# An AdaLN block: other places for the batch's products, and the second norm's sums on ScalarE

### What does this kernel compute?

```python
mod = (silu(c) @ wmod).reshape(8, 6, 1, -1)            # sa, ca, ga, sb, cb, gb
h = layernorm(x) * (1 + ca) + sa
q, k, v = split_heads(h @ w_qkv.T)                      # 16 heads of 8
a = stablemax3(q @ k.T * 8 ** -0.5)                     # x - max, then a cubic, then divided by its sum
x = x + ga * ((a @ v) @ w_out.T + b_out)
h = layernorm(x) * (1 + cb) + sb                        # the second norm
h = relu(s0 * [h, -h] @ W0) * 2
h = relu(s1 * h @ W1) * 2
x = x + gb * (s2 * h @ W2)
```

### What does the change do?

All products of a middle batch get other places; so do some at both ends. In batches 0 to 5, ScalarE takes x1 in four pieces and sums each as it copies it, GpSimd makes the mean, ScalarE sums the squares of x1 less the mean, and GpSimd makes the root; before, VectorE did this with bn_stats and bn_aggr in all batches but the last, and it still does in batch 6. The normalisation of batch 6 goes from VectorE to GpSimd. At the end, l1_3 of batch 6, the last square and the product that picks the last heads change their place.

```diff
 MAIN = [
-    ("hT", 1, [(0, "c", 4)]), ("q", 1, [(0, "d", 4)]), ("k", 1, [(1, "d", 4)]),
-    ("l1_0", -2, [(2, "c", 1), (2, "d", 1), (3, "c", 1), (3, "d", 1)]),
-    ("l1_1", -2, [(4, "c", 1), (4, "d", 1), (5, "c", 1), (5, "d", 1)]),
-    ("l1_2", -2, [(6, "c", 1), (6, "d", 1), (7, "c", 1), (7, "d", 1)]),
+    ("l1_0", -2, [(0, "c", 1), (0, "d", 1), (1, "c", 1), (1, "d", 1)]),
+    ("hT", 1, [(2, "c", 4)]), ("q", 1, [(2, "d", 4)]), ("k", 1, [(3, "c", 4)]),
+    ("l1_1", -2, [(3, "d", 1), (4, "c", 1), (4, "d", 1), (5, "c", 1)]),
+    ("l1_2", -2, [(5, "d", 1), (6, "c", 1), (6, "d", 1), (7, "c", 1)]),
+    ("v", 1, [(7, "d", 4)]),
     ("x1", -1, [(8, "c", 2), (8, "d", 2)]),
     ("l1_3", -2, [(9, "c", 1), (9, "d", 1), (10, "c", 1), (10, "d", 1)]),
-    ("v", 1, [(11, "c", 4)]),
-    ("y", -2, [(11, "d", 1), (12, "c", 1), (12, "d", 1), (13, "c", 1)]), ("h2T", -1, [(13, "d", 4)]),
+    ("y", -2, [(11, "c", 1), (11, "d", 1), (12, "c", 1), (12, "d", 1)]), ("h2T", -1, [(13, "d", 4)]),
     ("l0_0", -1, [(14, "c", 4)]), ("l0_1", -1, [(14, "d", 4)]),
     ("l0_2", -1, [(15, "c", 4)]), ("l0_3", -1, [(15, "d", 4)]),
 ]
...
-    ("l0_0", -1, [(11, "c", 4)]), ("l0_1", -1, [(12, "c", 4)]), ("l0_2", -1, [(13, "c", 4)]), ("l0_3", -1, [(14, "c", 4)]),
+    ("l0_0", -1, [(12, "b", 4)]), ("l0_1", -1, [(13, "b", 4)]), ("l0_2", -1, [(14, "b", 4)]), ("l0_3", -1, [(15, "b", 4)]),
...
-    ("l1_2", -2, [(2, "c", 4)]), ("l1_3", -2, [(4, "b", 2), (4, "c", 2)]), ("y", -2, [(5, "c", 3), (5, "d", 1)]),
+    ("l1_3", -2, [(0, "b", 3), (0, "c", 1)]), ("l1_2", -2, [(2, "c", 4)]), ("y", -2, [(5, "c", 3), (5, "d", 1)]),
...
-FILL = {(FIRST, n): ("v", 1) for n in range(13, 16)}
-FILL |= {(0, n): ("k", 2) for n in range(2, 12)} | {(0, n): ("v", 2) for n in range(12, 16)}
-FILL |= {(1, n): ("k", 3) for n in range(2, 8)} | {(1, n): ("x1", 1) for n in range(9, 12)} | {(1, 12): ("v", 3)}
+FILL = {(FIRST, n): ("v", 1) for n in range(13, 16)} | {(0, n): ("v", 1) for n in range(3)}
+FILL |= {(0, n): ("k", 2) for n in range(4, 8)} | {(0, n): ("v", 2) for n in range(8, 16)}
+FILL |= {(1, n): ("v", 2) for n in range(3)} | {(1, n): ("k", 3) for n in range(4, 8)}
+FILL |= {(1, n): ("x1", 1) for n in range(9, 14)}
...
-MAIN_AT = {"xbg": 6, "wog": 5, "den_sq": 6, "den_inv": 6, "att": 7, "st2": 9, "mv2": 10, "rs2": 11, "x1n": 11,
+MAIN_AT = {"xbg": 1, "wog": 2, "den_sq": 6, "den_inv": 6, "att": 7, "st2": 9, "mv2": 10, "mean2": 9, "sq2": 10, "rs2": 11, "x1n": 12,
            "w2g": 0, "xn": 10}
 AT = {b: MAIN_AT for b in range(FIRST, B)}
 AT[B - 1] = MAIN_AT | {"st2": 9, "mv2": 9, "rs2": 9, "x1n": 10}
-AT[B] = MAIN_AT | {"w2g": 0, "wog": 1, "xbg": 1}
+AT[B] = MAIN_AT | {"xbg": 0, "wog": 0, "w2g": 1}
...
+def on_scalar(beta):
+
+    return beta < B - 2
...
-                    product(B, "l1_3", B - 2): (SA[:, 0, :], product(B - 1, "l1_0", B - 2)),
+                    product(B, "l1_3", B - 2): (Z[:, 1, 0:S], None),
...
         def pe_tail(pe):
+            pe.wait_ge(s_xbg, B)
+            pe.wait_ge(s_taken["l1_3"], B - 1)
+            for t in range(TB):
+                nc.tensor.matmul(t_x1_banks[t // 2][:, t % 2, :], ident[:, :], xs[:, B - 1, t, :], start=(t % 2 == 0), stop=False,
+                                 skip_group_check=True)
+            pick_last(pe)
             pe.wait_ge(t_att, 1)
...
                         elif name == "x1":
-                            nc.scalar.activation(flat(xs[:, beta]), bank, ACT.Copy)\
-                                .then_inc(s_taken["x1"], 1)
+                            if on_scalar(beta):
+                                need(act, s_nm2, beta)
+                                for t in range(TB):
+                                    mm = nc.scalar.activation(xs[:, beta, t, :], bank[:, t * D:(t + 1) * D], ACT.Copy,
+                                                              accum_out=sum2[:, t:t + 1])
+                                mm.then_inc(s_taken["x1"], 1)
+                            else:
+                                nc.scalar.activation(flat(xs[:, beta]), bank, ACT.Copy).then_inc(s_taken["x1"], 1)
...
+            if at(s, "sq2", -1, b, n) and on_scalar(b - 1):
+                act.wait_ge(s_mean2, b)
+                for t in range(TB):
+                    mm = nc.scalar.activation(x1n[:, t, :], xs[:, b - 1, t, :], ACT.Square, bias=mean2[:, t:t + 1],
+                                              accum_out=sum_sq2[:, t:t + 1])
+                mm.then_inc(s_sq2, 1)
             prob_of(s - BEHIND)
...
             def norm_sums():
-                if at(s, "st2", -1, b, n):
+                if at(s, "st2", -1, b, n) and not on_scalar(b - 1):
...
-            if s == GROUPS - 1:
-                last_square(dve)
...
             if b == B and n == 0:
+                last_square(dve)
                 take_late(dve, B - 1, "l1_0")
                 take_late(dve, B - 1, "l1_1")
+                take_late(dve, B, "l1_3")
...
-            if n in (1, 2) and 0 <= b < B:
-                parts_of(b + 1, "qk"[n - 1])
-            if n in (3, 5):
-                v_in(b, 2 if n == 3 else 3)
+            if n in (3, 4) and 0 <= b < B:
+                parts_of(b + 1, "qk"[n - 3])
+            if n in (2, 5):
+                v_in(b, 2 if n == 2 else 3)
...
+            if at(s, "mean2", -1, b, n) and on_scalar(b - 1):
+                pool.wait_ge(s_taken["x1"], b)
+                need(pool, s_x1n, b - 1)
+                nc.gpsimd.tensor_scalar(mean2[:, :], sum2[:, :], -1.0 / D, 0.0, ALU.mult, ALU.add).then_inc(s_mean2, 1)
+            if at(s, "rs2", -1, b, n) and on_scalar(b - 1):
+                pool.wait_ge(s_sq2, b)
+                nc.gpsimd.tensor_scalar(rs2[:, :], sum_sq2[:, :], 1.0 / D, EPS, ALU.mult, ALU.add).then_inc(s_ve2, 1)
+                pool.wait_ge(s_ve2, b)
+                nc.gpsimd.tensor_tensor(rs2[:, :], rs2[:, :], half4, ALU.pow).then_inc(s_rs2, 1)
...
-            if at(s, "x1n", -1, b, n) and b < B - 1:
+            if at(s, "x1n", -1, b, n):
                 normalise_x1(b - 1)
...
-            if n == 3 and live(b + 1):
+            if n == (3 if b == FIRST else 5) and live(b + 1):
                 beta = b + 1
```

More of the change, by code:

```diff
@@ L210, in adaln_block @@
         st2 = sb("st2", [P, TB, 6])
+        sum2 = sb("sum2", [P, TB])
+        mean2 = sb("mean2", [P, TB])
+        sum_sq2 = sb("sum_sq2", [P, TB])
         mv2 = sb("mv2", [P, TB, 2])
@@ L329, in adaln_block @@
         s_st2 = sem("s_st2")
+        s_mean2 = sem("s_mean2")
+        s_sq2 = sem("s_sq2")
         s_mv2 = sem("s_mv2")
@@ L473, in misc_product @@
                 pe.wait_ge(s_mx, 2 * GROUPS)
+            elif first and b == B:
+                pe.wait_ge(s_cv, 2 * GROUPS)
             bank4 = bank.rearrange("p (t d) -> p t d", t=TB)
@@ L596, in with_v @@
                 mm.then_inc(s_pv, 1)
[L598 to L605, removed]
             def fill():
@@ L620, in pe_step @@
             misc("b")
-            if s == B * H - 1 + AV_BEHIND:
-                pick_last()
             scores(s + 1, 1)
@@ L638, in adaln_block, with pick_last @@
         t_y_banks = [tiles_of(Z[:, 0, 0:S]), tiles_of(Z[:, 0, S:2 * S])]
-        def pe_tail(pe):
+        def pick_last(pe):
+            pe.wait_ge(s_pick, 2)
+            pe.wait_ge(s_cv, 2 * GROUPS)
+            pe.wait_ge(s_ot, B * NQ)
+            for a in (1, 0):
+                nc.tensor.matmul(last_nd[:, a, :], pick[:, a, :], OT[:, (B * NQ - 1) % 2, :], start=True, stop=True)\
+                    .then_inc(s_picked, 1)
+        def pe_tail(pe):
+            pe.wait_ge(s_xbg, B)
[4 more added lines that the diff above has]
+            pick_last(pe)
             pe.wait_ge(t_att, 1)
             pe.wait_ge(s_wog, B)
-            pe.wait_ge(s_xbg, B)
             for t in range(TB):
[L645 to L648, removed]
+                nc.tensor.matmul(t_x1_banks[t // 2][:, t % 2, :], num[0:LAST, t * P:(t + 1) * P], woG[0:LAST, :],
+                                 start=False, stop=False, skip_group_check=True)
             pe.wait_ge(s_att, B)
@@ L1013, in norm_sums @@
                     bn.then_inc(s_st2, 1)
-                if at(s, "mv2", -1, b, n):
-                    dve.wait_ge(s_st2, b)
+                if at(s, "mv2", -1, b, n) and not on_scalar(b - 1):
+                    dve.wait_ge(s_st2, 1)
                     need(dve, s_x1n, b - 1)
@@ L1019, in norm_sums @@
                     bn.then_inc(s_mv2, 1)
[L1021 to L1030, removed]
             m = s + AHEAD
@@ L1038, in dve_step @@
             if b == B - 1:
-                norm_late()
+                norm_sums()
             cubic(s, 1)
@@ L1074, in dve_tail @@
             nc.vector.tensor_tensor(num[LAST:P], last_nd[:, 0, :], den[LAST:P], ALU.mult).then_inc(s_att, 1)
-            take_late(dve, B, "l1_3")
             dve.wait_ge(s_x1n, B - 1)
@@ L1210, in normalise_x1 @@
             def normalise_x1(beta):
+                if not on_scalar(beta):
+                    pool.wait_ge(s_mv2, 1)
```

(59 more changed lines are left out.)

### What did one profiled run look like?

One profiled execution on the slowest core, in us unless ns is written; L12 is line 12 of the kernel. 1 busy time (PEld: TensorE's weight loads), 2 busy tenths in 40 slices (PEclk: granted clock), 3 DMA queues, 4 the chain that ended last, 5 costly groups with the idle time before them and its releaser, 6 DMA issues.

```text
span 706.9 us, 9679 instructions
## 1 busy us (share of the span) xinstructions
PE 627.4 (89%) x3019; PEld 244.5 (35%) x3019; DVE 646.2 (91%) x768; ACT 598.8 (85%) x606; POOL 599.0 (85%) x390
## 2 busy tenths in 40 slices
PE   7577787877789999899989999899989999997798
PEld 5222222223222344233423333233423343334266
DVE  6899988989999999999999999999999999998943
ACT  2647877978899999999999989999999989998932
POOL 7769777897989999899989999899989989798920
PEclk9579999999999999999999999999999999999999
DMA  7514112141124222141224122241125112101001
GB/s 206 160 46 165 48 51 61 54 149 32 55 58 144 81 58 73 48 159 32 57 76 168 50 58 75 60 167 41 40 61 172 53 54 72 54 10 27 17 12 30
DMA packets 37783, 53.61 MB, mean 76 GB/s; under 512 B 11308, under 2 KB 20804, under 8 KB 37732
## 3 DMA queue, kind: packets, MB, share of 16 engines
q1 hardware_dynamic: 36766, 51.81, 24.1%
q10 hardware_dynamic: 966, 1.19, 0.6%
HBM read 29.17 MB, written 18.36 MB: 67 GB/s over the span
## 4 chain that ended last, share of the span: by engine, by line
PE 56%; DVE 17%; ACT 12%; issue 11%; POOL 2%; SPq 1%; DMA 1%; ACTq 0%; DVEq 0%; POOLq 0%
PE MB L515 13%; PE OP L593 12%; PE Z L561 9%; PE SA L576 8%; DVE cub L966 8%; DVE mx L975 7%; ACT sq L720 5%; ACT prob L734 4%; PE MB L528 3%; PE MB L505 2%; PE MB L612 2%; PE MB L486 1%; PE OP L443 1%; DVE st L1012 1%; PE MB L493 1%
## 5 line engine op out<-in xcount | busy, mean ns | idle before, releaser
L1201 POOL TENSOR_TENSOR cub<-cub 128x2048 f32<-128x2048 f32 x127 | 456.8, 3602 | 48.4 <-DVE cub L966 48.1
L720 ACT ACTIVATE sq<-Z,shift 128x1024 f32<-128x1024 f32 x256 | 282.3, 1116 | 58.5 <-PE Z L561 56.8
L966 DVE SCALAR_TENSOR_TENSOR cub<-sq,Z 128x1024 f32<-128x1024 f32 x256 | 309.8, 1211 | 13.0 <-ACT sq L720 12.2
L975 DVE TENSOR_REDUCE mx<-SA 128x2 f32<-128x1024 f32 x248 | 301.9, 1217 | 15.6 <-PE SA L576 12.2
L734 ACT ACTIVATE prob<-cub 128x2048 f32<-128x2048 f32 x128 | 244.3, 1910 | 0.4 <-PE OP L593 0.4
L576 PE MATMUL SA<-KH,QL 64*128 64x512 f32 x496 | 121.1, 485 | 33.4 <-DVE mx L975 29.3
L561 PE MATMUL Z<-QH,KH 64*128 64x512 f32 x512 | 128.8, 499 | 17.7 <-DVE cub L966 16.5
L593 PE MATMUL OP<-prob,Vq 128*16 128x512 f32 x1024 | 136.6, 607 | 0.0
L561 PEld LDWEIGHTS Z<-QH,KH 64*128 64x128 f32 x512 | 48.4, 185 | 197.6 <-DVE cub L966 121.6
L515 PE MATMUL MB<-hid,W 128*128 128x512 f32 x192 | 108.0, 645 | 0.0
L576 PEld LDWEIGHTS SA<-KH,QL 64*128 64x128 f32 x496 | 47.4, 187 | 111.1 <-DVE mx L975 89.4
(11 more groups left out here) (205 smaller groups left out, 501.6 us busy)
## 6 DMA issues: line engine op xcount, KB each, us to landing
QL<-parts_q SPq DMA_DIRECT2D x62, 128.0 KB, 2.6
KH<-parts_k SPq DMA_DIRECT2D x62, 128.0 KB, 2.7
QH<-parts_q SPq DMA_DIRECT2D x62, 128.0 KB, 2.7
parts_q<-SQ SPq DMA_DIRECT2D x28, 256.0 KB, 2.5
parts_k<-SK SPq DMA_DIRECT2D x28, 256.0 KB, 2.7
QH<-mp SPq DMA_DIRECT2D x253, 2.0 KB
nd<-OT SPq DMA_DIRECT2D x124, 32.0 KB
out<-y SPq DMA_DIRECT2D x7, 256.0 KB, 2.8
```

What stands on the lines that cost most here:

```text
L720: nc.scalar.activation(sq[:, h, :], Z[:, h, :], ACT.Square, bias=shift[:, 0:1]).then_inc(s_sq, 1)
L966: nc.vector.scalar_tensor_tensor(cub[:, m % RING, h, :], sq[:, h, :], CUB_ADD, Z[:, h, :], ALU.add, ALU.mult).then_inc(s_cv, 1)
L975: nc.vector.tensor_reduce(to, unit_bank(m, u)[:, :, :], AX_X, ALU.max).then_inc(s_mx, 1)
L1201: nc.gpsimd.tensor_tensor(ff, ff, ff, ALU.mult).then_inc(s_fp, 1)
```

### How long did it take before?

| | before |
|---|---|
| median of three runs | 709.76 us |
| the profiled execution, own time | 708.76 us |
| its span | 706.9 us |
| TensorE (PE) busy | 627.4 us, 89% |
| VectorE (DVE) busy | 646.2 us, 91% |
| ScalarE (ACT) busy | 598.8 us, 85% |
| GpSimd (POOL) busy | 599.0 us, 85% |
| share of the chain that ended last | PE 56%, DVE 17%, ACT 12%, issue 11%, POOL 2% |
| mean granted TensorE clock | 0.971 |

### What did the forecast say?

It took VectorE as the fullest of nearly balanced engines, a saving counting only as far as the next engine allows. About 3.5 us from the sums, 1 at the start and 1 at the end made 5.5, to 704.3 us, range 698 to 711.

### Faster or slower?

New time over old: 1.0147, so slower.

| | before | changed |
|---|---|---|
| median | 709.23 us (706.8 to 710.2, 4 runs) | 719.71 us (716.4 to 722.7, 4 runs) |
| ratio | | 1.0147, 95% interval 1.0110 to 1.0185 |
| the profiled execution, own time | 708.76 us | 716.42 us |
| its span | 706.9 us | 714.6 us |

The changed kernel is 1.5% slower. The page of the changed kernel: busy time and share of each engine, then the chain that ended last, by engine.

What follows compares the result with a forecast made beforehand.

Steps and rivals of the forecast that it cites:

- No single product sets the pace there.: Mid-kernel: engines nearly in balance, VectorE fullest at 77.8 of 80 us, TensorE 76.2, ScalarE 75.8, GpSimd 75.2.
- The placement term: Middle batches: new places spread products better around l0, but TensorE's 4.8 us wait for hT stays; counted as nothing.
- The sums on ScalarE: Six batches: VectorE sheds 1.2 us each, ScalarE gains at most 2.5; half of VectorE's saving counted, 0.6 a batch, about 3.5.
- The strongest way to the other side: ScalarE cannot absorb sums in steps 8 to 10, losing 1 us in six batches: 715.8 us; chance of slower 0.22.
- The start, 1 us: First two batches: fill products now cover steps 0 to 2, where VectorE idles 8 of 80 us; 1 us gained.
- The end, 1 us: Batch 6's norm leaves VectorE, which has gaps with TensorE at 640 us, and products go ahead of waits; 1 us gained.
- the prediction's own rival: Steps 8 to 10: ScalarE cannot absorb the sums, nothing gained elsewhere, 715.8 us; chance of slower 0.22.

### Why was the prediction wrong?

The forecast was 704.3 us, 5.5 us faster; it became 719.7 us, 10.5 us slower. The main cause is the term that was put at nothing: the new places of the products. With the second norm's sums back on VectorE and all else of the change left, the kernel took 717.9 us, 1.0150 of the kernel before: the whole loss. The places have two costs. First, k and l1_1, l1_1 and l1_2, and l1_2 and v now hand over the one bank MB within a step, in steps that TensorE fills; l1 and v waited 3.1 and 2.9 us for ScalarE's evictions in 400 us, and TensorE's steps of 4.72, 4.72 and 4.78 us became 4.95, 5.04 and 5.30. Second, the parts of q and k are written by DMA behind twelve other transfers that take 7.3 us to issue, so that KH, the rows of k that the next batch's scores and maxima need, goes out 42.3 us behind a batch's start and not 35.4. With both undone, and all else of the change left, the kernel took 711.4 us, 1.0040 of the kernel before in place of 1.0147, and a middle batch 78.2 us in place of 78.9 (78.0 before). Undone one at a time they gave nothing clear of the noise: 718.3 us without the handoffs within a step, where TensorE's wait for KH grew from 0.8 to 3.9 us in three batches, and 720.2 us with the writes put ahead of the twelve transfers.

Point by point:

- "No single product sets the pace there." This held as an average only. In steps 3 to 7 two long products or parts fill TensorE, whose step without a gap is 4.7 to 4.8 us, and every wait put there is lost. The prediction read shares of 80 us, and not the step where the wait falls.
- The placement term: the new places were said to spread the products better, the wait for hT to stay, and "I count nothing for it". This step failed: with the sums back on VectorE the new places still took 78.8 to 78.9 us a batch, where the old took 78.0. The wait of q for hT did stay at 4.8 us, as forecast; but three new waits of that kind came with the rotation, and they could have been read from the diff, where a "c" of one product is followed by a "d" of the next. The writes' move from step 3 to step 5, behind the twelve transfers, was listed in the diff and not followed through.
- The sums on ScalarE, forecast to gain 0.6 us a batch. This step failed too. The durations were right (0.39 us or less for each small activation) and the fit was not. On the old places they alone made the kernel 712.7 us, 1.0079, and a batch 0.6 us longer. Placed as in the whole change they were neutral: with the sums back on VectorE it took 717.9 us. With the handoffs and the queue's order undone, a batch took 78.2 us with the sums on ScalarE and 77.6 without. ScalarE had 4 us free in a batch, but not in the 1.5 us in step 10 ahead of an eviction for which TensorE waits, and free time elsewhere does not pay for that.
- The strongest way to the other side, that ScalarE cannot absorb the sums in steps 8 to 10 and loses 1 us a batch, came true nearby (step 11 went from 4.5 to 5.9 us) and at 0.6 us a batch where the sums were added alone. It is not the cause of this outcome, since taking the sums back from the whole change gave nothing.
- The start, 1 us. The profile shown had batch 2 begin 2.4 us earlier, at 201.0 us; three further kernels with almost the same start had it at 200.7, 206.4 and 208.1, and the kernel before at 203.4. Which stretches of batches 0 and 1 ran at the lower clock differed between them. No gain is shown.
- The end, 1 us. From batch 7's start it grew by 2.3 us in place of falling. The l0 products of batch 6 are made after VectorE wants them, and it idled 5.1 us ahead of three takes. Put back in the changed kernel they ended those waits and shortened these three steps by 2.5 us, and the whole took 716.8 us, too close to call. When they and the sums were put back in the kernel with the two main causes undone, it went from 711.4 to 704.1 us; this stretch went from 116.8 to 112.3 us, and the five middle batches, by the sums, gave another 3 us. In the first of these stretches the clock was at half for 10.2 us and in the second for 3.4, so that a part of the 4.5 us is the clock's.
- A part of the loss was no term at all: in the changed kernel's profile the clock fell for 3.4 us near the end of two middle batches, which cost about 1.5 us each.

The range of 698 to 711 us ended 1.2 us above the time before, although the prediction's own rival stood at 715.8 us. It took the balance of the engines for safety, and a move of products in a full kernel can lose as well as gain.

What stays open: how the 10.5 us of the medians divide between the waits and the clock, since only one execution of each kernel has a profile. The two edits that undo the main causes gave back 7.6 us by the ratios (1.0147 to 1.0040). Shorter middle batches explain 3.5 us of this (0.7 us in five). The same edits also put a part of y back into step 13, and in that kernel's profile the clock fell in no middle batch, where it had fallen in two. So a part of the 7.6 us may be the clock's; which part is not shown.

### What carries over to other kernels?

Where one bank carries a chain of products, look at each pair that follows within a step, and ask whether the engine that makes them has a gap in that step; a wait in a full step is lost whole, whatever the shares say. When work is moved, follow it through its DMAs: what is issued ahead of it on the queue counts as much as its size. And when undoing one suspect gives nothing, look where its wait went before letting it off: two limits that hide each other both look innocent alone, and the largest new share of the chain can be taken away without gain.

### What did the runs show of the hardware?

The granted clock of TensorE fell to half, 1.2 of 2.4 GHz, for 3.4 us in the middle of a kernel that keeps it over 90% busy (75.0 of 80 us). In the changed kernel, four stretches from step 12 of batch 2 into such a fall, and the like of the third in batch 3:

```profile
261.20:265.80 4.60, 4.38 (x29) 2.23 (x28) 4.56 (x5) 4.00 (x5) 4.50 (x6) 1.00 0.13 41
265.80:270.70 4.90, 4.53 (x32) 2.51 (x30) 4.83 (x8) 4.90 (x6) 4.65 (x3) 1.00 0.09 22
270.70:273.80 3.10, 2.26 (x14) 1.11 (x18) 3.10 (x4) 3.10 (x3) 3.10 (x2) 1.00 0.07 14
273.80:277.20 3.40, 3.40 (x12) 0.79 (x4) 2.66 (x3) 2.29 (x3) 3.40 (x3) 0.50 0.27 77
...
351.20:354.30 3.10, 2.14 (x14) 1.10 (x18) 3.10 (x4) 3.10 (x3) 3.10 (x2) 1.00 0.06 13
```

Ahead of the fall TensorE worked 2.26 of 3.1 us, in the step that has only h2T's transposes since y moved ahead. At the same place of the next batch it worked 2.14 of 3.1 us, and the clock stayed; so it did behind the like stretches of batches 4 and 5, with 2.20 and 2.15 us. Such a stretch alone does not decide it. Four of the kernels profiled have such a step 13, and in their 20 middle batches the clock fell five times at step 14 or 15; in the 30 of the six kernels that have a part of y there, it fell once, elsewhere. This suggests, and does not prove, that the emptied step makes a fall more likely. The Trainium skill, TensorE: Matmul & The Clock Gate, section "What's actually happening", says that "the default state is throttled, and activity releases the throttle"; the two falls of the changed kernel's middle batches, each behind a stretch in which TensorE worked 2.26 of 3.1 us, agree with it, and the three like stretches without a fall do not speak for it.
